# The last tile's output store: two transfers split by partition instead of by batch

### Which function is being tuned?

```python
x = layernorm(x + _gnn(x, adj, W1, b1, g1, be1, W2, b2, g2, be2))     # (16, 512, 128) float32
# _gnn: A_hat @ x, linear 128->256, batchnorm over all rows, relu, linear 256->128, batchnorm
x = layernorm(x + _euler(x, adj, alpha_train, w, d, fc_in_w, fc_in_b))
# _euler: h = x @ fc_in_w.T + fc_in_b, then 8 times
#   h = h + dt * (alph * 0.5 * (adj @ h - h) + h @ w_eff - h + x0)
return x
```

### What does the change do?

The last tile's two transfers are divided differently. Before, SyncE sent batch 0 of all 128 partitions and ScalarE's queue batch 1, each as 128 rows of 512 bytes. After, SyncE sends both batches of partitions 0 to 63 and ScalarE's queue both batches of partitions 64 to 127, each as 64 rows of 1 KB. Waits, semaphores, engines and the total of 128 KB stay.

```diff
@@ block.sync
             sp.wait_ge(out_dve, 1)
-            sp.dma_start(out[:, T - 1, 0], y_out[:, T - 1, 0]).then_inc(out_sent, 16)
+            sp.dma_start(out[0:P // 2, T - 1], y_out[0:P // 2, T - 1]).then_inc(out_sent, 16)
             sp.wait_ge(out_sent, 16 * (T + 1))
@@ block.scalar
             act.wait_ge(out_dve, 1)
-            act.dma_start(out[:, T - 1, 1], y_out[:, T - 1, 1]).then_inc(out_sent, 16)
+            act.dma_start(out[P // 2:, T - 1], y_out[P // 2:, T - 1]).then_inc(out_sent, 16)
```

### What did one profiled run look like?

One profiled execution on the slowest core, in us unless ns is written; L12 is line 12 of the kernel. 1 busy time (PEld: TensorE's weight loads), 2 busy tenths in 40 slices (PEclk: granted clock), 3 DMA queues, 4 the chain that ended last, 5 costly groups with the idle time before them and its releaser, 6 DMA issues.

```text
span 164.3 us, 2445 instructions; the slowest of 8 cores (163.5 to 164.3 us)
## 1 busy us (share of the span) xinstructions
PE 159.5 (97%) x802; PEld 130.5 (79%) x802; DVE 111.6 (68%) x225; ACT 107.2 (65%) x231; POOL 68.4 (42%) x69
## 2 busy tenths in 40 slices
PE   7999999999999999999999999999999999999990
PEld 6878888888888888888676655678789889999990
DVE  2289689986759668989999999889982133120343
ACT  5569799999788888656599999905761123200241
POOL 5160699969999998977700000231220000000000
PEclk9999999999999999999999999999999999999999
DMA  3779624120306000000000000000000000000003
GB/s 56 251 178 283 225 64 131 66 64 25 102 16 181 2 0 0 0 6 0 0 0 0 0 0 0 4 2 0 0 0 4 0 0 0 4 0 0 0 24 108
DMA packets 4044, 7.38 MB, mean 45 GB/s; under 512 B 448, under 2 KB 1216, under 8 KB 3904
## 3 DMA queue, kind: packets, MB, share of 16 engines
q1 hardware_dynamic: 3888, 7.15, 15.3%
q10 hardware_dynamic: 144, 0.07, 0.1%
HBM read 6.69 MB, written 0.52 MB: 44 GB/s over the span
## 4 chain that ended last, share of the span: by engine, by line
PE 97%; DVE 1%; ACT 0%; issue 0%
PE banks L1076 50%; PE banks L1141 8%; PE banks L1142 8%; PE banks L1145 8%; PE banks L1258 6%; PE banks L1102 3%; PE banks L1107 3%; PE banks L1267 2%; PE banks L1304 1%; PE banks L1196 1%; PE banks L1306 1%; PE banks L1310 1%; PE banks L1090 1%; PE banks L1158 1%; PE banks L1283 1%; PE banks L1096 1%
## 5 line engine op out<-in xcount | busy, mean ns | idle before, releaser
L1141 PE MATMUL banks<-Ah_hi,X_hi 128*128 128x512 f32 x56 | 21.8, 390 | 0.0
L1142 PE MATMUL banks<-Ah_lo,X_hi 128*128 128x512 f32 x56 | 21.8, 390 | 0.0
L815 DVE TENSOR_TENSOR ag_lo<-ag,ag_hi 128x512 fp32r<-128x512 f32 x15 | 17.6, 1175 | 4.6 <-ACT ag_hi L526 3.6
L389 POOL TENSOR_TENSOR X_lo<-X_ring,X_hi 128x512 fp32r<-128x512 f32 x12 | 17.8, 1484 | 6.4 <-DVE ag_lo L815 6.3
L819 DVE BATCH_NORM_STATS2 st<-zT 128x6 f32<-128x512 f32 x28 | 19.1, 682 | 0.2 <-ACT zT L533 0.2
L627 ACT ACTIVATE zT<-zT,small 128x1024 f32<-128x1024 f32 (+1 forms) x18 | 18.5, 1086 | 0.4 <-DVE small L881 0.4
L533 ACT ACTIVATE zT<-banks 128x512 f32<-128x512 f32 x32 | 17.5, 594 | 0.6 <-DVE st L829 0.5
L811 DVE TENSOR_TENSOR ag<-banks,dinv_row 128x512 f32<-128x512 f32 x16 | 11.0, 687 | 7.1 <-PE banks L1145 6.5
L1036 DVE TENSOR_TENSOR V_lo<-banks,V_hi 128x256 fp32r<-128x256 f32 x12 | 4.7, 423 | 15.6 <-ACT V_hi L701 15.6
L1145 PE MATMUL banks<-Ah_hi,X_lo 128*128 128x512 f32 x56 | 15.0, 389 | 0.0
L701 ACT ACTIVATE V_hi<-banks 128x256 fp32r<-128x256 f32 x12 | 4.4, 384 | 16.1 <-PE banks L1076 16.1
(11 more groups left out here) (216 smaller groups left out, 428.1 us busy)
## 6 DMA issues: line engine op xcount, KB each, us to landing
X_ring<-x SPq DMA_DIRECT2D x14, 256.0 KB, 3.0
A_T<-adj_t SPq DMA_DIRECT2D x4, 256.0 KB, 5.4
A_n<-adj SPq DMA_DIRECT2D x1, 1024.0 KB, 8.1
X_own<-x SPq DMA_DIRECT2D x2, 256.0 KB, 4.1
out<-y_out SPq DMA_DIRECT2D x3, 128.0 KB, 1.8
raw<-weights SPq DMA_DIRECT2D x1, 320.0 KB, 4.4
vec<-vectors SPq DMA_DIRECT2D x1, 73.5 KB, 1.9
out<-y_out SPq DMA_DIRECT2D x1, 64.0 KB, 1.6
```

Of the source, the lines that this page charges most:

```text
L389: pool.tensor_tensor(X_lo[:, b % 2], x_tile(b), X_hi[:, b % 2].bitcast(F32), ALU.subtract).wait_op(X_hi_ready, b, GE).then_inc(X_split, 1)
L815: dve.tensor_tensor(ag_lo[:, b % 2], ag_32[:, b % 2], ag_hi[:, b % 2].bitcast(F32), ALU.subtract).wait_op(ag_hi_ready, b + 1, GE).then_inc ...
L1141: pe.matmul(bank[b % 2], X_hi[:, b % 2, k], Ah_hi[:, t], start=t == 0, stop=False)
L1142: pe.matmul(bank[b % 2], X_hi[:, b % 2, k], Ah_lo[:, t], start=False, stop=False)
```

### How long did it take before?

| what | value |
|---|---|
| time, median of 3 runs | 165.9 us (165.82 to 166.12) |
| profiled execution, its own time | 165.93 us |
| span of the slowest core in it | 164.3 us (cores: 163.5 to 164.3) |
| TensorE busy | 159.5 us, 97% of the span |
| VectorE busy | 111.6 us, 68% |
| ScalarE busy | 107.2 us, 65% |
| GpSimd busy | 68.4 us, 42% |
| written to HBM | 0.52 MB |

### What was expected?

The last tile's store was taken to set the end: ScalarE's issue at 162.11 plus its 1.9 us landing gives 164.0. From 165.9 us, minus 0.07 for longer rows and 0.05 for fewer, came 165.8 us, range 165.45 to 166.1.

### What happened to the run time?

The kernel needs nearly the same time, 0.19% more.

With the change the kernel takes 166.18 us (median of 15 runs, 165.98 to 166.34) against 165.84 us before (15 runs, 165.46 to 166.12): ratio 1.0019, 95% interval 1.0012 to 1.0025. It is slower by about 0.3 us. That is small, about 0.2% (the interval reaches to either side of 0.2%), but it lies wholly on the slow side, and 166.18 is above the predicted range.

The account below looks back on a forecast made before the run.

Parts of the forecast that it names:

- A change within 0.2%: Whole kernel: the time stays within 0.2% (0.33 us) of the time before; chance 0.68.
- a fixed delay ahead of the first byte: Last tile's stores: the wait from issue to first byte, 162.11 to 162.90, barely depends on the transfer's size.
- The term of 0.05 us for half as many rows: Last tile's stores: half as many rows may shorten the preparation of the transfer, an estimated gain of 0.05 us.
- The term of 0.07 us for rows of 1 KB: Last tile's data: rows of 1 KB save about one slice against 512 bytes, 0.06 to 0.07 us.
- The way to the slow side that was named: Last tile's stores: both on the same half of the engines, 0.63 us of data doubles, 166.5 us; slower by over 0.2%: 0.09.

### Why was the prediction wrong?

The measured outcome was 166.18 us against 165.84 before, ratio 1.0019 (1.0012 to 1.0025); the forecast was 165.8 us with a range of 165.45 to 166.1.

**Main cause.** Each of the two last stores now covers 64 partitions, and a store of 64 partitions takes longer to issue (the instruction that starts it) and starts its data later than one of 128. In the kernel itself the issue grew from 0.33 and 0.37 us to 0.54 and 0.56, and the first byte moved from 0.79 to 1.13 us after ScalarE's issue began. The transfer that lands last went from 1.9 to 2.2 or 2.3 us. No compute runs beside it: from the start of that issue to the end of the span the eight cores took 2.20 us in the mean before and 2.58 after, which covers the 0.34 us that the kernel lost. Sent alone in SyncE's idle time, 64 KB landed after 1.6 to 1.7 us as 128 rows of 512 bytes and after 1.9 to 2.0 us as 64 partitions of 1 KB.

**What was right.** Only the two stores changed, they lie wholly on the path that sets the end, and what comes before them did not move. A change within 0.2% was the likeliest case given, and the loss is about 0.2%. That is luck rather than insight: the smallness was argued from two gains of 0.05 and 0.07 us, and what came was a loss from a cost that the sum left out.

**The step that failed: "a fixed delay ahead of the first byte".** The prediction took that delay as independent of the shape, because stores of 64 and of 128 KB landed nearly alike. But all of those rows were of stores over 128 partitions. They said nothing of 64. The sum held no term for a longer delay, and the delay grew by 0.34 us. A sweep over the count, each store alone in SyncE's idle time, gave an issue of 0.31 to 0.36 us at 128, 112, 96, 80, 48, 32 and 16 partitions, and 0.47 to 0.55 at 64. In the changed kernel the issue grew by 0.2 us, and behind it another 0.13 us was lost: the first byte came 0.47 us after SyncE's issue ended before (162.43 to 162.90), and 0.60 us after (162.70 to 163.30).

**The term of 0.05 us for half as many rows** had the wrong sign: the issue became 0.2 us longer. The number of rows alone is not what the issue time follows: 64 rows taken from 32 partitions issue in 0.33 us, and 128 rows of 512 bytes taken from 64 partitions in 0.63 to 0.66. At the same 128 partitions, two rows in place of one do cost about 0.05 us (0.39 to 0.40 against 0.34 to 0.36). With the halves kept but the rows put back to 512 bytes, the kernel took 166.68 us against 165.97 (ratio 1.0044, 1.0030 to 1.0058), worse than the change itself.

**The term of 0.07 us for rows of 1 KB** did not appear in the changed kernel: the time in which the DMA engines move the last tile even grew, from 6.5 slices of 62.5 ns (0.41 us) to 6.4 slices of 70 ns (0.45 us). With the whole tile sent as one transfer of 128 rows of 1 KB that time fell to 0.33 us, so over all 128 partitions a gain of about that size may be there, though one queue in place of two may be its reason. The kernel's time does not show it: 166.06 us against 165.97 (ratio 1.0007, 0.9993 to 1.0022).

**The way to the slow side that was named** was that 64 partitions might use only half of the DMA engines, for 166.5 us. In the trace the busy share of the sixteen reaches nine tenths, so no half lay idle. There is a relative of it that is real and small: sent alone, a store from either half of the partitions moved at 205 to 232 GB/s in its busiest 150 ns, one from partitions 32 to 95 or from every second partition at 273 to 321. The Trainium skill, in "SBUF — State Buffer", section "Door 1: The DMA port swizzle", says that a transfer's rate depends on how many of 16 ports its partitions reach, and that either half of the partitions reaches only 8. These stores agree with it. It is not what set the end here: with even and odd partitions, which lie across both halves, the data took 0.36 in place of 0.45 us, but the issue stayed at 0.55 and 0.58 us, the last landing at 2.2 to 2.4 us, and the kernel took 166.51 us against 165.97 (ratio 1.0035, 1.0022 to 1.0047).

**The test of the cause.** Split by partition with the same rows of 1 KB, but as 96 and 32, the kernel issued in 0.35 and 0.41 us, landed last after 2.0 to 2.1 us and took 165.99 us against 165.87 (ratio 1.0010, 1.0001 to 1.0019). From the last issue to the end of the span it took 2.33 us in the mean, against 2.20 before and 2.58 with two times 64 partitions. So about two thirds of the loss are gone, though the split as such was kept. What is left, 0.1 us, goes with ScalarE's landing of 2.0 to 2.1 against 1.9 us; why that one is later is open. By the kernel's time alone the two are less plainly apart: the intervals of 1.0010 and of the change's 1.0019 overlap.

**Open.** Why the issue of 64 partitions is slow where those of 48 and 80 are not; no count between these was measured. Why the even and odd split ends its data about 0.1 us sooner and lands no sooner, and why its kernel lost 0.54 us when its last store took no longer than that of the halves (2.58 us each from issue to the end of the span).

The Trainium skill, in "DMA: Bandwidth & Descriptors", section "Rules for kernel authors", advises against two transfers of disjoint partition halves and for one over 128 partitions. The runs bear that out as far as they go: one transfer over 128 was within the noise of the kernel before, two halves cost about 0.2% (ratio 1.0019).

### What carries over to other kernels?

When a store or load sets the end, read its issue time in the timeline as well as its landing, and compare shapes by a few stores sent alone in a queue's idle time: their issue times agreed within 0.01 us over eight cores, where the whole kernel's time gave its answer to 0.1%. A fixed cost that was read from transfers of one shape is known for that shape only. In this kernel, a last tile in transfers over all 128 partitions was the quickest, whether two of 512-byte rows or one of 1 KB rows, and two of 64 partitions the shape to avoid. Transfers of 96 and 32 partitions lay between.

### What did the runs show of the hardware?

- The issue of a plain store on SyncE's queue took 0.31 to 0.36 us at 16, 32, 48, 80, 96, 112 and 128 partitions with one row each, and 0.47 to 0.56 us at 64, for the lower half, the upper half, the middle and every second partition, the same within 0.01 us on eight cores for each store. Two rows of 512 bytes per partition made it 0.39 to 0.40 us at 128 and 0.63 to 0.71 at 64.
- Behind the issue of 64 partitions the first byte also comes later, 0.60 against 0.47 us after SyncE's issue has ended. For stores sent alone the data begins about 0.8 us after the start of the issue at 48, 80, 96, 112 and 128 partitions and 1.05 to 1.2 us after it at 64.
- Sent alone, 96 partitions with 96 KB land after 1.7 to 1.8 us, partitions 0 to 63 or 64 to 127 with 64 KB after 1.9 to 2.0 us.
- A 64 KB store of the 64 partitions of one half of SBUF moves at 205 to 232 GB/s in its busiest 150 ns, one of 64 partitions across both halves at 273 to 321.
